# Branch products from fp16 parts, norms and head sums on GpSimd, and the second layer's chunks in the order 1, 2, 0, 3

## The diff under test

The branch's two input products (gates and skip) are made from fp16 parts, three fp16 products in place of one of float32, as the preparation's products were already; their weights are scaled and split into parts as well (the size, scale and split steps grow from three to five weights). Norms move from ScalarE to GpSimd, and the sum over heads of the chosen keys and values moves from VectorE to GpSimd, in pairs of tiles and by repeated halving, for all chunks but the first of layer 0. Halves, bias sums and the final sums of the branch are made in two parts each. The second layer's chunks are worked on in the order 1, 2, 0, 3 in place of 1, 0, 2, 3, the steps at which pieces of preparation and branch come in are others, and the model's figures that make the list of work are changed.

```diff
+POOLED = {(l, c) for l in range(2) for c in range(NCH)} - {(0, 0)}
...
-    + [(1, c, g) for c in (1, 0, 2, 3) for g in range(NG)]
+    + [(1, c, g) for c in (1, 2, 0, 3) for g in range(NG)]
...
-    return [("stats", l, c), ("norm", l, c)] + ([] if (l, c) in SINGLE else [("halve", l, c)]) + [("turn", l, c, 0), ("turn", l, c, 1), ("gate", l, c), ("pick", l, c),
-            ("q", l, c, 0), ("kv", l, c, 0), ("choose", l, c, 0), ("qout", l, c, 0), ("q", l, c, 1),
-            ("kv", l, c, 1), ("choose", l, c, 1), ("qin", l, c, 0), ("qout", l, c, 1),
-            ("kv", l, c, 2), ("choose", l, c, 2), ("kv", l, c, 3), ("choose", l, c, 3), ("qin", l, c, 1),
+    return [("stats", l, c), ("norm", l, c)] + ([] if (l, c) in SINGLE else [("halve", l, c, dc) for dc in range(DC)]) \
+        + [("turn", l, c, 0), ("turn", l, c, 1), ("gate", l, c), ("pick", l, c),
+            ("q", l, c, 0), ("kv", l, c, 0)] + ([] if (l, c) in POOLED else [("choose", l, c, 0)]) \
+        + [("qout", l, c, 0), ("q", l, c, 1), ("kv", l, c, 1), ("choose", l, c, 1), ("qin", l, c, 0), ("qout", l, c, 1),
+            ("kv", l, c, 2)] + ([] if (l, c) in POOLED else [("choose", l, c, 2)]) + [("kv", l, c, 3), ("choose", l, c, 3), ("qin", l, c, 1),
             ("kpack", l, c), ("keys", l, c)] + ([("dpack", l), ("dkeys", l)] if c == 1 else [])
...
-    return [("stats", 2, c), ("norm", 2, c), ("turn", 2, c, 0), ("turn", 2, c, 1), ("gates", c, 0), ("gates", c, 2),
-            ("gates", c, 1), ("scan", c), ("skip", c, 0), ("skip", c, 1), ("rec", c, 0), ("rec", c, 1), ("add", c)]
+    return [("stats", 2, c), ("norm", 2, c), ("halve", 2, c, 0), ("halve", 2, c, 1), ("turn", 2, c, 0), ("turn", 2, c, 1), ("bsum", c, 0), ("bsum", c, 1),
+            ("gates", c, 0), ("dev", c), ("gates", c, 2), ("gates", c, 1), ("scan", c), ("skip", c, 0), ("skip", c, 1),
+            ("rec", c, 0), ("add", c, 0), ("rec", c, 1), ("add", c, 1)]
...
-SPLIT = [("scale", n) for n in range(2)] + [("split", n) for n in range(3)]
-SIDE_WORK = [(-9, -9, prepare(0, 1)), (3, 15, [("size",)] + SPLIT), (25, 25, [("bias",)]), (25, 25, prepare(0, 2)),
-             (62, 64, prepare(0, 3)), (78, 78, branch(0)), (81, 100, prepare(1, 0)), (120, 130, branch(1)),
-             (135, 145, prepare(1, 1)), (164, 172, branch(2)), (172, 174, prepare(1, 2)), (174, 198, branch(3)),
-             (198, 211, prepare(1, 3))]
+SPLIT = [("scale", n) for n in range(2)] + [("split", n) for n in range(5)]
+SIDE_WORK = [(-10, 5, prepare(0, 1)), (5, 5, [("bias",)]), (16, 23, [("size",)] + SPLIT), (28, 38, prepare(0, 2)),
+             (38, 38, prepare(0, 3)), (80, 101, branch(0)), (109, 123, prepare(1, 0)), (124, 130, branch(1)),
+             (134, 134, prepare(1, 1)), (153, 166, branch(2)), (166, 177, prepare(1, 2)), (180, 199, branch(3)),
+             (202, 212, prepare(1, 3))]
...
-SAME_MODE, MAXIMA_FIRST, LOOK = 400, 500, 300
-AHEAD, LOSS = 12, (("PE", 1.0), ("DVE", 1.0), ("ACT", 0.5))
+SAME_MODE, MAXIMA_FIRST, LOOK = 400, 500, 400
+AHEAD, LOSS = 12, (("PE", 0.75), ("DVE", 1.0), ("ACT", 1.0))
...
-                if l == 2:
-
-                    own(g_.tensor_tensor(r1[:, :], var1[:, :], half[:, 0:TC], op=ALU.pow))
-                    own(g_.tensor_tensor(r2[:, :], var[:, :], half[:, TC:2 * TC], op=ALU.pow))
-                    g_.tensor_tensor(s1[:, :], r1[:, :], r2[:, :], op=ALU.mult).then_inc(s_dev, 1)
+
+            def norm(e):
+                _, l, c = e
+                k = NO[e]
+                pool.wait_ge(s_std, k + 1)
+                if k:
+
+                    pool.wait_ge(s_fill, filled(TURNS[k - 1]))
+                for t in range(TC):
+                    last = g_.tensor_scalar(u[:, t, :], x_sb[:, TC * c + t, :], rstd[:, t:t + 1], shift[:, t:t + 1],
+                                            ALU.mult, ALU.add)
+                last.then_inc(s_ln, 1)
...
             def halve(e):
 
-                pool.wait_ge(s_ln, NO["norm", e[1], e[2]] + 1)
-                own(g_.tensor_copy(u_x[:, 0, :, :], u[:, :, :]))
-                g_.tensor_tensor(u_x[:, 1, :, :], u[:, :, :], u_x[:, 0, :, :], op=ALU.subtract).then_inc(s_half, 1)
+                _, l, c, dc = e
+                pool.wait_ge(s_ln, NO["norm", l, c] + 1)
+                whole, first = u[:, :, dc * P:(dc + 1) * P], u_x[:, 0, :, dc * P:(dc + 1) * P]
+                own(g_.tensor_copy(first, whole))
+                g_.tensor_tensor(u_x[:, 1, :, dc * P:(dc + 1) * P], whole, first, op=ALU.subtract).then_inc(s_half, 1)
...
+            def choose(e):
+
+                _, l, c, t = e
+                n = prep_no(l, c)
+                pool.wait_ge(s_rd, FREED["kv", l, c, t])
+                if t == 1:
+
+                    pool.wait_ge(s_krow, n)
+                pairs = prod[:, t - 1:t + 1, :].rearrange("p t (a x) -> p (t a) x", a=2)
+                m = D // 2
+                while m > HD:
+                    own(g_.tensor_tensor(pairs[:, :, 0:m], pairs[:, :, 0:m], pairs[:, :, m:2 * m], op=ALU.add))
+                    m //= 2
+                last = g_.tensor_tensor(kv[:, t - 1:t + 1, :].rearrange("p t (a d) -> p (t a) d", a=2),
+                                        pairs[:, :, 0:HD], pairs[:, :, HD:2 * HD], op=ALU.add)
+                if t == TC - 1:
+                    last.then_inc(s_kv, 1)
...
-                elif kind == "norm":
-                    c = e[2]
-
-                    pool.wait_ge(s_ln, NO[e] + 1)
-                    g_.tensor_tensor(bands(c), bands(c), b_sum[:, :].unsqueeze(1).to_broadcast([P, TC, D]),
+                elif kind == "bsum":
+                    _, c, i = e
+
+                    pool.wait_ge(s_ln, NO["norm", 2, c] + 1)
+                    rows = bands(c)[:, 2 * i:2 * i + 2, :]
+                    g_.tensor_tensor(rows, rows, b_sum[:, :].unsqueeze(1).to_broadcast([P, 2, D]),
                                      op=ALU.add).then_inc(s_xb, 1)
+                elif kind == "dev":
+
+                    pool.wait_ge(s_var, NO["stats", 2, e[1]] + 1)
+                    if e[1]:
+
+                        pool.wait_ge(s_ra, FREED["skip", e[1] - 1, 1])
+                    own(g_.tensor_tensor(r1[:, :], var1[:, :], half[:, 0:TC], op=ALU.pow))
+                    own(g_.tensor_tensor(r2[:, :], var[:, :], half[:, TC:2 * TC], op=ALU.pow))
+                    own(g_.tensor_tensor(s1[:, :], r1[:, :], r2[:, :], op=ALU.mult))
+                    if e[1] == 0:
+                        pool.wait_ge(s_zmul, 1)
+                    g_.tensor_scalar(s1[:, :], s1[:, :], z_rec[:, 1:2], None, ALU.mult).then_inc(s_dev, 1)
...
                 elif kind == "add":
-                    c = e[1]
-                    pool.wait_ge(s_rd, FREED["rec", c, 1])
-                    pool.wait_ge(s_ra, FREED["skip", c, 1])
-                    g_.tensor_tensor(bands(c), bands(c), sk[:, :, :], op=ALU.add).then_inc(s_x2, 1)
+                    _, c, i = e
+                    pool.wait_ge(s_rd, FREED["rec", c, i])
+                    pool.wait_ge(s_ra, FREED["skip", c, i])
+                    rows = bands(c)[:, 2 * i:2 * i + 2, :]
+                    g_.tensor_tensor(rows, rows, sk[:, 2 * i:2 * i + 2, :], op=ALU.add).then_inc(s_x2, 1)
...
-            def norm(e):
-                k = NO[e]
-                act.wait_ge(s_std, k + 1)
-                if k:
-
-                    act.wait_ge(s_fill, filled(TURNS[k - 1]))
-                _, l, c = e
-                for t in range(TC):
-                    last = a_.activation(u[:, t, :], x_sb[:, TC * c + t, :], ACT.Identity,
-                                         scale=rstd[:, t:t + 1], bias=shift[:, t:t + 1])
-                last.then_inc(s_ln, 1)
...
+                first = DC * (3 * D + H)
+                v_.tensor_reduce(z_part[:, 0:1], squared[:, 0:first], axis=AX, op=ALU.max)
+                v_.tensor_reduce(z_part[:, 1:2], squared[:, first:at], axis=AX, op=ALU.max).then_inc(s_size, 1)
...
-                    pe.wait_ge(s_bias, 1)
-                    for dc in range(DC):
-                        last = mm(bank[:, :], w_in_sb[:, dc, b * S:(b + 1) * S], u2t[:, dc, :],
-                                  start=dc == 0, stop=dc == DC - 1)
+                    pe.wait_ge(s_wx, 5)
+                    for n, (dc, (u_part, w_part)) in enumerate((dc, uw) for dc in range(DC) for uw in products):
+                        last = mm(bank[:, :], w_in_x[:, w_part, dc, b * S:(b + 1) * S], u2t_x[:, dc, u_part, :],
+                                  start=n == 0, stop=n == 3 * DC - 1)
                 elif kind == "skip":
                     _, c, i = e
                     for t in range(2):
-                        for dc in range(DC):
-                            q0 = (2 * i + t) * P
-                            last = mm(bank[:, t * D:(t + 1) * D], u2t[:, dc, q0:q0 + P], w_skip_sb[:, dc, :],
-                                      start=dc == 0, stop=dc == DC - 1)
+                        q0 = (2 * i + t) * P
```

(131 more changed lines are left out.)

55 lines of the change are left out of this document (25 added, 30 removed).

## The program it belongs to

```python
x = x + 0.5 * ffn(layernorm(x), W_gate, W_qkv)        # layer 0
x = x + branch(layernorm(x), gamma, beta, W_in, b_in, W_out, b_out, W_skip, b_skip)
x = x + 0.5 * ffn(layernorm(x), W_gate, W_qkv)        # layer 1
# x: 1 x 2048 x 256 float32

def ffn(x):           # 16 heads of 16
    gating = softmax(x @ W_gate.T); idx = argmax(gating)
    q, k, v = split(x @ W_qkv.T)
    k_shared = k of the head idx; v_shared = max(gating) * v of the head idx
    return softmax(causal(q @ k_shared.T / 4)) @ v_shared        # each head's queries, shared keys

def branch(x):        # S = 128
    u = layernorm(x) * gamma + beta
    delta, b, c = split(u @ W_in + b_in)
    alpha = sigmoid(delta)
    h[t] = (1 - alpha[t]) * h[t-1] + alpha[t] * b[t]
    return (h * tanh(c)) @ W_out + b_out + x @ W_skip + b_skip
```

## The kernel as it stood

| | us |
|---|---|
| median of 3 runs | 934.8 (933.85 to 934.95) |
| profiled execution, its own time | 931.48 |
| its span | 929.6 |
| TensorE matmul busy | 860.4 (93%) |
| VectorE busy | 798.4 (86%) |
| ScalarE busy | 709.0 (76%) |
| GpSimd busy | 212.8 (23%) |

### Its profile

How to read it: one execution, slowest core, us unless ns; L and a number is a source line. 1 busy time by engine, 2 the same in 40 slices (tenths; PEclk the granted TensorE clock), 3 DMA queues, 4 the chain that set the end, 5 groups by cost and what they waited for, 6 DMA issues and landing times.

```text
span 929.6 us, 18195 instructions
## 1 busy us (share of the span) xinstructions
PE 860.4 (93%) x6212; PEld 287.3 (31%) x6212; DVE 798.4 (86%) x2271; ACT 709.0 (76%) x1186; POOL 212.8 (23%) x422
## 2 busy tenths in 40 slices
PE   8897798989899989999999999989799999999997
PEld 6432223222233432223332243333332222222221
DVE  5998898999899789999867999979799999999920
ACT  2264376688879769997789867758689999999997
POOL 2032233111304322032212234144421101110110
PEclk9896689998999999999999999999899999999999
DMA  6110000100010001000010000100020000000000
GB/s 181 47 58 1 1 1 12 48 1 2 1 58 2 1 18 41 2 1 1 2 41 18 2 2 1 59 1 24 1 81 1 2 1 2 24 2 2 1 2 24
DMA packets 20235, 17.97 MB, mean 19 GB/s; under 512 B 4128, under 2 KB 20144, under 8 KB 20144
## 3 DMA queue, kind: packets, MB, share of 16 engines
q1 hardware_dynamic: 19328, 16.00, 5.7%
q10 hardware_dynamic: 816, 0.80, 0.2%
HBM read 10.24 MB, written 6.29 MB: 18 GB/s over the span
## 4 chain that ended last, share of the span: by engine, by line
PE 33%; DVE 13%; issue 7%; ACT 6%; POOL 2%; DMA 0%; POOLq 0%; SPq 0%; DVEq 0%; ACTq 0%
PE ps L1682 13%; PE ps L1648 8%; PE ps L1670 7%; DVE ps L1373 5%; ACT probs L1160 4%; DVE mxp L1370 3%; PE ps L1614 2%; DVE mxp L1373 1%; ACT relu L1148 1%; DVE kv L1340 1%; PE ps L1621 1%; PE ps L1657 1%; PE ps L1566 1%; PE ps L1628 1%; PE ps L1490 1%
## 5 line engine op out<-in xcount | busy, mean ns | idle before, releaser
L1160 ACT ACTIVATE probs<-ps 128x1024 f32<-128x1024 f32 (+5 forms) x841 | 553.9, 735 | 107.3 <-PE ps L1670 102.9
L1370 DVE TENSOR_REDUCE mxp<-ps 128x1 f32<-128x512 f32 x512 | 321.2, 684 | 35.6 <-PE ps L1648 31.3
L1682 PE MATMUL ps<-probs,v_l 128*32 128x512 f32 (+3 forms) x2560 | 306.3, 555 | 19.3 <-POOL probs L929 17.2
L1648 PE MATMUL ps<-k_tl,q_t 48*128 48x512 f16 (+3 forms) x1152 | 253.6, 358 | 12.7 <-DVE mxp L1373 4.6
L1670 PE MATMUL ps<-q_t,k_tl 50*128 50x512 f16 (+3 forms) x1280 | 245.0, 359 | 16.4 <-DMA q_t<-m_row 6.6
L1373 DVE CUSTOM_DVE_ANT_0 ps<-ps,mask 128x384 f32<-128x384 f32 (+3 forms) x512 | 233.6, 525 | 12.5 <-PE ps L1648 11.1
L929 POOL TENSOR_SCALAR_AFFINE_SELECT probs<-probs 128x256 f32<-128x256 f32 x256 | 102.2, 410 | 492.5 <-ACT probs L1160 490.2
L1648 PEld LDWEIGHTS ps<-k_tl,q_t 48*128 48x128 f16 x1152 | 74.1, 95 | 194.7 <-DVE mxp L1370 77.9
L1670 PEld LDWEIGHTS ps<-q_t,k_tl 50*128 50x128 f16 x1280 | 65.0, 94 | 190.5 <-ACT probs L1160 82.7
L1373 DVE DVE_READ_ACCUMULATOR2_ANT mxp<- 128x1 f32 x640 | 90.5, 141 | 0.0
L1373 DVE CUSTOM_DVE_ANT_0 ps<-ps,relu 128x512 f32<-128x512 f32 x128 | 85.8, 717 | 3.2 <-PE ps L1648 2.4
(11 more groups left out here) (167 smaller groups left out, 557.1 us busy)
## 6 DMA issues: line engine op xcount, KB each, us to landing
q_t<-q_scratch SPq DMA_DIRECT2D x96, 64.0 KB, 2.2
q_scratch<-q_part SPq DMA_DIRECT2D x16, 256.0 KB, 2.2
x_sb<-in_L_attn_x_dram SPq DMA_DIRECT2D x4, 512.0 KB, 8.3
out_dram<-x_sb SPq DMA_DIRECT2D x4, 512.0 KB, 3.0
q_t<-m_row SPq DMA_DIRECT2D x64, 4.0 KB
wqkv_n<-in_L_ffn_W_qkv_dram ACTq DMA_DIRECT2D x1, 768.0 KB, 6.9
w_in_sb<-in_L_attn_W_in_dram SPq DMA_DIRECT2D x1, 384.0 KB, 6.0
w_skip_sb<-in_L_attn_W_skip_dram SPq DMA_DIRECT2D x1, 256.0 KB, 5.5
```

The costliest lines, as they stand in the source:

```text
L1160: last = a_.activation(out if len(banks) == 1 else out[:, n:n + 1, :], bank[:, :, P * i:QW], ACT.Exp, scale=SCALE / LIFT ** 2)
L1370: last = v_.tensor_reduce(to, scores, axis=AX, op=ALU.max)
L1648: last = mm(bank[:, col:col + w], q_rows(ROWS_X, c, g, hh, i * P, P), keys, start=True, stop=True)
L1682: last = mm(out_bank[VW * hh:VW * hh + VW, P * i:QW], v_l[:, l, kt, :], probs[:, s % NB, hh, P * i:QW], start=j == 0, stop=j == key_tiles( ...
```

## Expected

TensorE was taken to set the pace over most of the span, idle about 69 of 929.6 us. From 934.8 us, 6 for products and 9 for idle time were subtracted: about 919 us, 8 times in 10 between 903 and 937.

## Timing with the edit

New time over old: 0.966, so faster.

| | before | after |
|---|---|---|
| median, us | 934.9 (4 runs) | 903.5 (4 runs, 898.6 to 907.6) |
| ratio | | 0.966 (95%: 0.963 to 0.969) |
| span of the profiled execution, us | 929.6 | 902.7 |
| TensorE matmul busy, us | 860.4 | 844.9 |
| TensorE without a matmul, us (span less busy) | 69.2 | 57.8 |

What follows compares the result with a forecast made beforehand.

Steps and rivals of the forecast that it cites:

- The cheaper products: TensorE, the branch's gates and skip in fp16 parts: net about 1.6 us saved per chunk, 6 us in four chunks.
- a dearer turn: TensorE, the turn into two fp16 parts: perhaps 0.8 us more per chunk, set against the cheaper products.
- The idle stretches: 200:250 and 650:700, TensorE busy 45.09 and 44.09 of 50 us: VectorE and ScalarE said to hold it up.
- The lighter engines: VectorE gives up 28.5 us of sums, ScalarE 25.0 us of norms; 9 of TensorE's 69 idle us were taken as gain.
- some 5 for new work: Two further weights and the larger size step: said to give back some 5 us of the relief.
- The list of work: New order of the work: said to leave the work unchanged, and given nothing.
- The strongest way to the other side: GpSimd's queue: added norms, halves and sums delay masks or keys, some 23 us more, about 942 us; slower given 0.15.

## Afterwards

### Why the prediction had the direction right and the size wrong

The prediction was 919 us, a gain of 16; the kernel took 903.5, a gain of 31, at the edge of the range of 903 to 937.

**The cheaper products: right, somewhat small.** The sum gave 6 us to the branch's products on TensorE, about 10 from gates and skip less 3 for a dearer turn, rounded down. The busy time of gates and skip fell by 8.3 us (gates 22.0 to 17.4, skip 15.4 to 11.7); the eighteen gate products came out as reckoned, 12 of them in 2.76 us. The turns grew by only 0.6 us in all (14.7 to 15.3), so 7.7 us were left. Six float32 products of 512 columns had taken 5.31 us, 0.88 each, against 0.22 in fp16. The Trainium skill, "FP8 and Floating Point Precision", TensorE Precision Notes, says that a true float32 product takes four passes; the trace agrees, 0.88 to 0.22.

**The idle stretches: misread.** The prediction said that VectorE and ScalarE hold TensorE up in the two slack stretches of the kernel before, from their busy times alone. TensorE's own waits there say otherwise. In 650:700 it was idle for 5.9 us, and 3.9 of them were for masks on GpSimd; the next wait in size, for ScalarE, was 0.6. In 200:250 masks were the largest wait too, 1.4 of 4.9 us. The lines for 650:700 are:

```profile
PE ps L1682 <- POOL probs L929: 3.9, 2, 2.6
PE ps L1670 <- ACT probs L1160: 0.6, 1, 0.6
```

In the whole span the waits for masks fell by 16.4 us, from 17.2 to 0.8, and all of TensorE's idle time by 11.4: the other waits didn't shrink in sum.

**The lighter engines: mis-sized.** The sum turned 28.5 us of VectorE and 25 us of ScalarE, less some 5 for new work, into 9 us, since only the stretches where TensorE waits could use them. Their busy times fell by 20.2 and 17.2 us. With norms and sums put back on their old engines, and the list of work made anew for them, the kernel took 933.9 us; two lists made anew for the new engines took 912.9 and 917.6. That is 16 to 21 us, about twice the term, with one list on the side of the old engines. It isn't in TensorE's idle time, which is 63.6 us with the old engines and 64.8 and 62.3 with the new; TensorE's busy time is 864.5 against 847.8 and 853.6. So the reason given for the 9 us doesn't hold, and how lighter engines shorten TensorE's busy time the runs don't show.

**The list of work: given nothing; together with the misread waits, this is the step that failed.** The prediction said that the new order leaves the work unchanged and gave it nothing. It put the model's new figures into no term, though the diff shows that the model now counts each diagonal step's masks in GpSimd's queue. And it took TensorE's 17.2 us of waits for masks only as a sign of what could go worse when GpSimd got more to do. They went the other way, to 0.8 us, with GpSimd 85 us busier. With the masks taken out of the model's queue again, and nothing else changed, the kernel took 949.8 us and waited 14.8 us for masks, although the same pieces of work stood on the same engines. That is 32 to 37 us more than the two other lists with masks counted, so more than the wait itself: TensorE was also busy 21 us longer, at a mean granted clock of 0.940 in place of 0.963. It is one list, but those two differ by only 5 us. Waits for masks were 14.8 to 30.4 us in the four kernels whose model left the masks out, 0.5 to 2.6 us in the six kernels with the changed work or its list rules whose model counted them, and 7.5 us in the kernel before with its masks counted but much of the other work on GpSimd not.

**The main cause**, then: the list of work now knows GpSimd's queue, so that TensorE's waits for masks fell from 17.2 to 0.8 us, and on such a list the lighter VectorE and ScalarE are worth 16 to 21 us. Neither the old rules nor the old engines do as well: the new engines with all the old rules of the list took 985.0 us, 50 more than before, and the old engines with the new list kept took 965.2. Compared between lists made anew alone, the kernel before stands at 960.3 us; new products and rules with the old engines brought it to 933.9, and the new engines to 912.9 and 917.6. So both parts count, and with the masks left out the kernel with the lighter engines is slower than the kernel before (949.8 us). Against the sum, the engines' term fell short by 7 to 12 us; by subtraction from the 31 us, not by a run, 3 to 7 are left for the list. A sum of parts on an unchanged schedule couldn't see that, and it came to half of the gain.

**The strongest way to the other side** (pieces of 2 to 3 us on GpSimd delaying masks, 942 us) was a true mechanism, and the change avoided it by its model. With the masks uncounted the kernel took 949.8 us. That this lies near 942 is in part luck: the prediction added 23 us of waits to 919, while the run waited 14 us longer for masks than the changed kernel and took 46 us more than its 903.5.

**What else is in the 31 us.** They are also a difference of two particular lists. One neutral figure of the model changed (490 ns for 500) made the kernel before 25 us slower and the kernel after 14 us slower. Compared between two such lists the kernels stand at 960.3 and 917.6 us, 43 apart. That the kept lists were picked for their times is an inference; that they are better than the others tried here, by 9 to 25 us in three of three, is measured.

**What stays open.** With the chunk order put back the kernel took 919.2 us, but two lists made anew with the order kept took 912.9 and 917.6, so 2 to 6 us at most speak for the order, and less than lists differ among each other. Counting the masks by itself brought the kernel before from 960.3 to 950.1 us, one list against one list. All the old rules together cost 35 us more than the uncounted masks alone (985.0 against 949.8); the start steps and the weights of lost time were not put back by themselves. How the 16 to 21 us of the engines divide between norms and sums was not tried.

### What to carry to other kernels

Where a kernel's order of work is made by a model, a change has to be judged as work plus order: here the moved work with the old rules of the list, and the new list with the work moved back, were 50 and 30 us slower than the kernel before, where both together won 31. A wait of the busiest engine for a short step on a lightly used one (0.4 us masks behind 4 us of other work on GpSimd) is a reserve to be had by ordering that queue, before it is a risk. What holds the busiest engine up in a slack stretch is read from its waits, not from the busy times of the others. And before a part is put back and its loss called its worth, the list should be remade once with a neutral figure: here that alone moved the time by 9 to 25 us.

### What the runs showed of the hardware that was not expected

A mask on GpSimd took 408 ns as a rule (median of 256 in the kernel after) but up to 1327. The trace after shows the longest beside VectorE's scan:

```profile
526.25 2.40 POOL L960 TENSOR_SCALAR_AFFINE_SELECT probs<-probs 128x256 f32<-128x256 f32 x4
...
526.73 1.36 DVE L1492 TENSOR_TENSOR_SCAN hst<-wqkv_n,hst,th 128x512 f32<-128x512 f32 x1
```

Four masks together took 2.40 us there. In the two traces of before and after, the five masks of over 500 ns all ran beside a VectorE instruction that multiplies or scans tensors in SBUF. The Trainium skill, "GPSIMD Engine Reference", Specifications, says that GpSimd shares its SBUF interfaces with VectorE and meets contention from VectorE's instructions with two SBUF inputs; these rows agree. They are few: VectorE's own reductions kept their duration (684 ns before, 682 after) with GpSimd 85 us busier.

Lost order costs TensorE more than the wait. The run with all the old rules of the list did the products of the kernel after, yet its TensorE was busy 884.0 us in place of 844.9, at a mean granted clock of 0.914 in place of 0.963. The granted clock stands at full speed (2.4 GHz) or at half (1.2 GHz), so by an estimate from these means and the spans of 984.9 and 902.7 us, some 169 us of that run were at half and some 67 of the kernel after; with only the masks uncounted (0.940 of 941.8 us) it was 113. In a stretch of the run with all the old rules TensorE was busy for 2.37 of 5 us, with a wait of 2.15 us for masks, and the clock fell to half:

```profile
720.00:725.00 5.00, 2.37 (x21) 1.24 (x18) 4.86 (x18) 1.09 (x2) 2.41 (x6) 0.85 0.24 79
725.00:730.00 5.00, 1.29 (x8) 0.36 (x7) 2.90 (x14) 1.35 (x3) 0.73 (x1) 0.50 0.32 107
```

Six products took 2.74 us soon after, and six of the same form 1.47 us at full speed (735:740 shows 1.00):

```profile
731.05 2.74 PE L1635 MATMUL ps<-wqkv_x,ut_x 128*128 128x512 f16 x6
...
735.98 1.47 PE L1635 MATMUL ps<-wqkv_x,ut_x 128*128 128x512 f16 x6
```
